# Eigenvector search with two interleaved pivot chains and kept pivots; layer norms of the last two layers applied by ScalarE

**Profiler page.** The page is one execution under the profiler, slowest core; times in us unless marked ns, Lnnn a source line. Parts: engine busy times, 40 slices in busy tenths (PEclk is TensorE's granted clock), DMA queues, the critical chain, the costliest instruction groups (busy, mean ns, idle before and its releaser), DMA issues.

```text
span 1940.0 us, 64642 instructions
## 1 busy us (share of the span) xinstructions
PE 1430.6 (74%) x26068; PEld 990.7 (51%) x26068; DVE 1460.0 (75%) x6422; ACT 790.2 (41%) x1851; POOL 607.1 (31%) x940
## 2 busy tenths in 40 slices
PE   4899999999999999868789999960000336666764
PEld 2777777777777777643334542220000225555554
DVE  2677776777776776788888888888888665877885
ACT  1666666666666666537344443320000001322232
POOL 2333333333333333327456554440000001121111
PEclk9999999999999999989889999985555657887887
DMA  2000000000000000000000000000000000001000
GB/s 91 5 15 15 16 15 15 15 15 15 15 16 15 15 15 10 4 1 1 1 0 1 1 1 0 1 0 1 0 0 11 1 0 22 22 22 43 22 22 22
DMA packets 32420, 24.45 MB, mean 13 GB/s; under 512 B 2544, under 2 KB 29072, under 8 KB 32144
## 3 DMA queue, kind: packets, MB, share of 16 engines
q1 hardware_dynamic: 32144, 20.55, 3.5%
HBM read 11.49 MB, written 4.19 MB: 8 GB/s over the span
## 4 chain that ended last, share of the span: by engine, by line
PE 40%; DVE 39%; issue 16%; POOL 2%; DMA 1%; SPq 1%; ACT 1%; POOLq 0%; DVEq 0%; ACTq 0%
DVE bank L835 11%; DVE arena L836 8%; PE bank L1364 6%; PE bank L1339 5%; PE bank L1371 4%; PE bank L1474 4%; PE bank L1487 3%; PE bank L1442 3%; DVE arena L915 3%; DVE rec L914 2%; PE bank L1345 2%; PE bank L1388 2%; PE bank L1426 2%; POOL rstd L432 2%; PE bank L1526 2%
## 5 line engine op out<-in xcount | busy, mean ns | idle before, releaser
L1608 PE MATMUL bank<-arena,wih 128*128 128x512 f32 (+1 forms) x504 | 296.5, 728 | 3.4 <-ACT arena L1245 2.5
L1245 ACT ACTIVATE arena<-bank,bias 128x512 f32<-128x512 f32 (+1 forms) x252 | 157.2, 635 | 214.2 <-PE bank L1614 191.1
L835 DVE RECIPROCAL bank<-arena 128x28 f32<-128x28 f32 x635 | 213.4, 336 | 21.7
L1204 ACT ACTIVATE arena<-bank,rinv 128x258 f32<-128x258 f32 x256 | 122.2, 477 | 261.3 <-PE bank L1364 147.2
L430 POOL TENSOR_TENSOR rstd<-mv,epsn 128x4 f32<-128x4 f32 x64 | 13.0, 204 | 575.8 <-DVE mv L660 575.8
L1608 PEld LDWEIGHTS bank<-arena,wih 128*128 128x128 f32 x504 | 97.8, 197 | 151.5 <-issue 138.2
L836 DVE SCALAR_TENSOR_TENSOR arena<-bank,cb,arena 128x28 f32<-128x28 f32 x635 | 156.9, 247 | 22.7
L1364 PE MATMUL bank<-framed 128*128 128x129 f32 x1024 | 164.6, 283 | 12.4 <-DVE framed L744 12.3
L1665 PE MATMUL bank<-ident,lo 128*128 128x128 f32 x4 | 1.2, 462 | 212.5 <-DVE ticked L945 212.5
L1364 PEld LDWEIGHTS bank<-framed 128*128 128x128 f32 x1024 | 139.6, 192 | 26.0 <-DVE framed L744 17.4
L456 POOL TENSOR_TENSOR U<-proj,al 128x256 f32<-128x256 f32 x128 | 94.0, 735 | 151.9 <-ACT al L1210 150.7
(11 more groups left out here) (399 smaller groups left out, 3416.0 us busy)
## 6 DMA issues: line engine op xcount, KB each, us to landing
arena<-in_x_dram SPq DMA_DIRECT2D x32, 256.0 KB, 3.4
arena<-arena SPq DMA_DIRECT2D x16, 256.0 KB, 2.3
out_dram<-arena SPq DMA_DIRECT2D x16, 256.0 KB, 2.3
arena<-arena SPq DMA_DIRECT2D x4, 128.0 KB, 2.4
adj_sb<-in_adj_dram SPq DMA_DIRECT2D x1, 256.0 KB, 3.8
w<-in_L_gnn_W_dram SPq DMA_DIRECT2D x1, 192.0 KB, 2.3
w<-in_L_gnn_W_dram SPq DMA_DIRECT2D x3, 64.0 KB, 2.1
theirs<-mine SPq DMA_DIRECT2D x10, 14.0 KB, 1.8
```

What stands on the lines that cost most here:

```text
L835: link(dve.reciprocal(rec_b, piv[:, t - 1, :]))
L1204: act.activation(vcopy[sp_][:, 0:ROW], rows[sp_], ACT.Copy, scale=rinv2[:, 0:1]).then_inc(lz_copy, 1)
L1245: act.activation(dst[s][:, 0, 0:M], gate_bank(s, g, t)[:, 0:M], f, bias=bias[:, c:c + 1]).then_inc(gates_sb[s], 1)
L1608: return pe.matmul(dst, wih[:, 4 * (p_ - 1) + g, :], window(i, s, p_, nbat, nw, t), start=True, stop=last)
```

**Starting point.**

- time, median of 3 runs: 1939.96 us (1937.82 to 1944.02)
- profiled execution, own time: 1942.12 us
- its span: 1940.0 us
- busy share: PE 74%, DVE 75%, ACT 41%, POOL 31%
- chain that ended last, by engine: PE 40%, DVE 39%, issue 16%, POOL 2%
- granted TensorE clock, mean: 0.879

**Task.**

```python
x = _layernorm(x + _L0_gnn_ref(x, L0_gnn_W, adj), axis=-1)      # masked attention, 4 heads
x = _layernorm(x + _L1_gnn_ref(x, adj, ...), axis=-1)           # two graph convolutions, then LSTMs over windows of 1..4 nodes
x = _layernorm(x + _L2_gnn_ref(x, adj, ...), axis=-1)           # spectral filter
x = _layernorm(x + _L3_gnn_ref(x, adj, L3_gnn_W, L3_gnn_a), axis=-1)   # additive attention
...
def _L2_gnn_ref(features, A, W1, b1, W2, b2):
    ...
    L_norm = d_inv_sqrt[:, None] * L * d_inv_sqrt[None, :]
    _, U = jnp.linalg.eigh(L_norm)
    agg = jnp.einsum('mn,bnd->bmd', U.T, features)
    h = jax.nn.relu(agg @ W1 + b1)
    out = h @ W2 + b2
    return jnp.einsum('nm,bmd->bnd', U, out)
```

**Patch.**

- Pivot steps: the 28 columns are split into two chains of 14, whose reciprocals and multiply-adds are issued in turn, each waiting only for its own chain. There are four passes instead of five.
- The pivots of the last pass are kept: the trial value nearest each eigenvalue is picked, its first 128 pivots are taken out of the pass by a mask, a product and a reduction, and only the other 128 steps are run at the final value.
- The two halves of the matrices in the eigenvector, sign and refinement stages are handled by one instruction of double width where there were two.
- The residual sum of the second norm is done by TensorE (through the identity) for sixteen units written out one by one, placed beside the eigenvector and refinement stages; ScalarE makes its sums and squares and applies the norm, GpSimd makes scale and shift. ScalarE also applies the third and fourth norm. The loops of the last two layers are written out.
- The adjacency matrix, the first block of `x` and one weight are loaded first, and half of the first unit's projections run before the Laplacian is done.

The core of the diff:

```diff
-        PASSES = 5
-        PER_C = 24
+        PASSES = 4
...
+            def plink(ins_):
+
+                P_.inc(ins_)
+                pool.wait_ge(P_.sem, P_.value())
+
+            def scale_and_shift(s, ready, out_sem, i, mv, rstd, shift):
+
+                pool.wait_ge(ready[s], i + 1)
+                plink(pool.tensor_tensor(rstd[s][:], mv[s][:, :, 1], epsn[:], ALU.add))
+                plink(pool.tensor_tensor(rstd[s][:], rstd[s][:], mhalf[:], ALU.pow))
+                plink(pool.tensor_tensor(shift[s][:], rstd[s][:], mv[s][:, :, 0], ALU.mult))
+                pool.tensor_tensor(shift[s][:], shift[s][:], minus[:], ALU.mult).then_inc(out_sem[s], 1)
+
+            def norm2(u):
+
+                sm_, rs_, sh_ = sums[u % 2], rstd2[u % 2], shift2[u % 2]
+                pool.wait_ge(sum2_sb, u + 1)
+                plink(pool.tensor_tensor(sm_[:], sm_[:], per_feature[:], ALU.mult))
+                plink(pool.tensor_tensor(sh_[:], sm_[:, 0:4], sm_[:, 0:4], ALU.mult))
+                plink(pool.tensor_tensor(rs_[:], sm_[:, 4:8], sh_[:], ALU.subtract))
+                plink(pool.tensor_tensor(rs_[:], rs_[:], epsn[:], ALU.add))
+                plink(pool.tensor_tensor(rs_[:], rs_[:], mhalf[:], ALU.pow))
+                pool.tensor_tensor(sh_[:], sm_[:, 0:4], rs_[:], ALU.mult).then_inc(r2, 1)
...
+            sp.dma_start(adj[:], ins["adj"].rearrange("(b p) n -> p b n", p=P)).then_inc(adj_w0_loaded, 16)
+            xd_ = ins["x"].rearrange("b (h p) d -> p (b h) d", p=P)
+            od_ = out.rearrange("b (h p) d -> p (b h) d", p=P)
+
+            sp.dma_start(xn[0], xd_[:, 0:4, :]).then_inc(x_in[0], 16)
+            sp.dma_start(w0[:], ins["L0_gnn_W"]).then_inc(adj_w0_loaded, 16)
+            for t, src in ((wg0[:], ins["L1_gnn_Wg0"]), (wg1[:], ins["L1_gnn_Wg1"]),
...
             def pivots(t0, t1):
 
+                updated, turned = [D.value(), D.value()], [0, 0]
                 for t in range(t0, t1):
-                    dve.wait_ge(D.sem, D.value())
-                    link(dve.reciprocal(rec_b, piv[:, t - 1, :]))
-                    D.inc(dve.scalar_tensor_tensor(piv[:, t, :], rec_b, cb[:, t:t + 1], piv[:, t, :], ALU.mult, ALU.add))
+                    for c, f in enumerate(CHAINS):
+                        dve.wait_ge(D.sem, updated[c])
+                        turned[c] = D.inc(dve.reciprocal(rec_b[:, f], piv[:, t - 1, f]))
+                    for c, f in enumerate(CHAINS):
+                        dve.wait_ge(D.sem, turned[c])
+                        updated[c] = D.inc(dve.scalar_tensor_tensor(piv[:, t, f], rec_b[:, f], cb[:, t:t + 1], piv[:, t, f],
+                                                                    ALU.mult, ALU.add))
...
+            def last_swap(n_):
+
+                last = piv[:, HALF - 1, :]
+                dve.wait_ge(D.sem, D.value())
+                link(dve.reciprocal(rec[LEFT, :], last[LEFT, :]))
+                link(dve.tensor_scalar(mine[LEFT, 0:F], rec[LEFT, :], b2[LEFT, HALF:HALF + 1], None, ALU.mult))
+                link(dve.tensor_copy(mine[RIGHT, 0:F], last[RIGHT, :]))
+                h = HALF // 2
+                link(dve.tensor_scalar(below[:], piv[:, h:2 * h, :], 0.0, None, ALU.is_lt))
+                link(dve.memset(below[RIGHT, h - 1, :], 0.0))
+                link(dve.scalar_tensor_tensor(below[:], piv[:, 0:h, :], 0.0, below[:], ALU.is_lt, ALU.add))
+                link(dve.tensor_tensor(below[:, 0:h // 2, :], below[:, 0:h // 2, :], below[:, h // 2:h, :], ALU.add))
+                dve.tensor_reduce(mine[:, F:2 * F], below[:, 0:h // 2, :].rearrange("p t f -> p f t"), AX.X, ALU.add).then_inc(swap_rdy, 1)
+                D.inc(dve.tensor_scalar(piv[:], piv[:], 1e38, -1e38, ALU.min, ALU.max))
+                dve.wait_ge(swapped, 32 * n_ + 32)
+                link(dve.tensor_tensor(mine[:], mine[:], theirs[:], ALU.add))
+
+            def nearest():
+
+                four = lambda t: t.rearrange("p (m g) -> p m g", g=G)
+                link(dve.tensor_scalar(idx4[:], idx4[:], 1.0, None, ALU.max))
+                link(dve.tensor_tensor(four(cntb[:]), four(gpts[:]), bc(idx4[:], G), ALU.is_equal))
+                link(dve.scalar_tensor_tensor(lo4[:], idx4[:], wid[:, 0:1], lo4[:], ALU.mult, ALU.add))
+                D.inc(dve.tensor_tensor(tpiv[:, :, HALF:NODES], ca[:, HALF:NODES].rearrange("p (o t) -> p o t", o=1).to_broadcast([P, 4, HALF]),
+                                        bc(lo4[:], HALF), ALU.subtract))
+                link(dve.tensor_tensor(piv[:], piv[:], cntb[:].rearrange("p (o f) -> p o f", o=1).to_broadcast([P, HALF, F]), ALU.mult))
+                D.inc(dve.tensor_reduce(tpiv[:, :, 0:HALF], piv[:].rearrange("p t (m g) -> p m t g", g=G), AX.X, ALU.add))
...
-            link(dve.scalar_tensor_tensor(lo4[:], wid[:, 0:1].to_broadcast([P, 4]), 0.5, lo4[:], ALU.mult, ALU.add))
-            D.inc(dve.tensor_tensor(tpiv[:], ca[:].rearrange("p (o t) -> p o t", o=1).to_broadcast([P, 4, NODES]),
-                                    bc(lo4[:], NODES), ALU.subtract))
-            for t in range(1, NODES):
+            nearest()
+            for t in range(HALF, NODES):
                 dve.wait_ge(D.sem, D.value())
-                link(dve.reciprocal(rec[:, 0:4], tpiv[:, :, t - 1]))
-                D.inc(dve.scalar_tensor_tensor(tpiv[:, :, t], rec[:, 0:4], cb[:, t:t + 1], tpiv[:, :, t], ALU.mult, ALU.add))
+                link(dve.reciprocal(rec_b[:, 0:4], tpiv[:, :, t - 1]))
+                D.inc(dve.scalar_tensor_tensor(tpiv[:, :, t], rec_b[:, 0:4], cb[:, t:t + 1], tpiv[:, :, t], ALU.mult, ALU.add))
...
-            def norm2_stats(i):
-                for s in range(2):
-                    dve.wait_ge(t_ps[s], i + 1)
-                    link(dve.tensor_tensor(y[s], t_b[s][:].rearrange("p (a b) -> p a b", b=P), x1[:, bass.ds(8 * i + 4 * s, 4), :], ALU.add))
-                    norm_stats(s, y[s], v2)
-
-            def norm2_apply(i):
-                for s in range(2):
-                    norm_apply(s, y[s], y[s], r2, i, y2)
...
-            norm2_stats(0)
-            norm2_apply(0)
+                    norm_stats(s, x3[i % 2][s], v4, st4, mv4)
+
             filter_bias(0)
             norm3_stats(0)
-            norm3_apply(0)
-            with dve.Fori(0, ITERS - 1) as i:
-                D.enter(i, PER_C)
...
+            own_scores(0)
+            for i in range(ITERS):
                 scores(0, i)
-                filter_bias(i + 1)
+                if i + 1 < ITERS:
+                    filter_bias(i + 1)
                 scores(1, i)
-                norm3_stats(i + 1)
+                if i + 1 < ITERS:
+                    norm3_stats(i + 1)
                 norm4_stats(i)
-                norm4_apply(i)
-                norm3_apply(i + 1)
-                D.leave(ITERS - 1)
-            for s in range(2):
-                scores(s, ITERS - 1)
-            norm4_stats(ITERS - 1)
-            norm4_apply(ITERS - 1)
+                if i + 1 < ITERS:
+                    own_scores(i + 1)
...
+            def sums2(u):
+
+                act.wait_ge(sum2_ps, u + 1)
+                for c in range(4):
+                    act.activation(unit(u)[:, c, :], ps[SUM_BANK[u]][:, c * P:(c + 1) * P], ACT.Identity,
+                                   accum_out=sums[u % 2][:, c:c + 1])
+                for c in range(4):
+                    j = act.activation(junk2[u % 2][:, c, :], ps[SUM_BANK[u]][:, c * P:(c + 1) * P], ACT.Square,
+                                       accum_out=sums[u % 2][:, 4 + c:5 + c])
+                j.then_inc(sum2_sb, 1)
+
+            def apply2(u):
+
+                act.wait_ge(r2, u + 1)
+                for c in range(4):
+                    j = act.activation(unit(u)[:, c, :], unit(u)[:, c, :], ACT.Identity, bias=shift2[u % 2][:, c:c + 1],
+                                       scale=rstd2[u % 2][:, c:c + 1])
+                j.then_inc(x2_sb, 1)
+
+            def apply3(s, i):
+
+                act.wait_ge(r3[s], i + 1)
+                for c in range(4):
+                    j = act.activation(x3[i % 2][s][:, c, :], y[s][:, c, :], ACT.Identity, bias=shift3[s][:, c:c + 1],
+                                       scale=rstd[s][:, c:c + 1])
+                j.then_inc(y3[s], 1)
+
+            def apply4(s, i):
+
+                act.wait_ge(r4[s], i + 1)
+                wait_from(act, stored[s], 16 * i)
+                for c in range(4):
+                    j = act.activation(x4[s][:, c, :], x3[i % 2][s][:, c, :], ACT.Identity, bias=shift4[s][:, c:c + 1],
+                                       scale=rstd4[s][:, c:c + 1])
+                j.then_inc(y4[s], 1)
...
+            def sum2(u):
+
+                if u == 0:
+                    for s in range(2):
+                        pe.wait_ge(hid[s], LSTM_HID)
+                        pe.wait_ge(gates_sb[s], GATES[LSTM_HID])
+                    pe.wait_ge(swap_rdy, PASSES + 1)
+                bank = ps[SUM_BANK[u]]
```

(192 more changed lines are left out.)

285 lines of the change are left out of this document (112 added, 173 removed).

**After the run.** Change in run time: -17.0%.

The changed kernel takes 1611.8 us (median of 4 runs, 1610.1 to 1613.6) against 1941.1 us (1937.8 to 1944.0): a ratio of 0.830, 95% interval 0.829 to 0.832.

The account below looks back on a forecast made before the run. Bounds: the wait for the adjacency matrix, VectorE's dependent pivot steps, and dependencies between engines in the last two layers' loop. Terms 18 + 101 + 52 + 13 + 18 + 65 + 5 = 272 us off, so 1668 us, range 1630 to 1710.

Parts of the forecast that it names:

- the worth of the two pivot chains: Pivot steps on VectorE: halves of dependent instructions overlap, 0.63 us a step against 0.65, 13 us off in four passes.
- the limit of the last layers: Last two layers' loop: about 10 us an iteration leave VectorE, TensorE's in-order chain then binds; 65 us off, 5 at entry.
- double width: Eigenvectors, signs and refinement: double-width instructions take 18 us off.
- Start: Before the first Lanczos product: matrix first in the queue and half of the projections earlier take 18 us off.
- Pass and kept pivots: Pivot stage: one pass of about 101 us goes; half of the final 255 steps remain, with 9 us for picking, 52 off.
- The 30 us for TensorE's chain: Last layers' loop: TensorE's in-order chain holds the period near 30 us, against 38.7 us an iteration.
- The LSTM has ended well before: Beside the pivot steps: the LSTM on TensorE ends well before VectorE's chain, which bounds the time there; no size given.
- The way to a slower kernel: Pivot steps: halves don't overlap and cost as much as the whole, adding 332 us, 2013 us in all; slower 0.02.

**Why it became faster, and why by more than forecast.**

**The main cause is the shorter chain of dependent pivot steps on VectorE: 197 of the 332 us by which the profiled span shrank** (144 in the passes, 53 in the final pivots). Adding one pass to the changed kernel cost 92 us, so this chain did set the end of its stage. Of the rest, 89 us came from the last two layers, 28 from eigenvectors, signs and refinement, 19 from the start. The dropped pass, the two chains and the norms were put back one at a time; the shares of the kept pivots, the double width and the start are read from the stretches only.

**Two steps of the prediction failed: the worth of the two pivot chains, 13 us forecast and 46 measured, and the limit of the last layers, where 70 us were forecast from taking work off VectorE and 89 came, most of it because TensorE no longer waited 9 us an iteration behind the norms and own scores in VectorE's queue.** A third term, double width, was 10 us too small. Either of the first two alone would have left the time within the range; together they took it out.

**Start: right.** The prediction took 18 us off for loading the matrix first and doing half of the first projections early; the first Lanczos product moved from 41.0 to 22.2 us.

**Pass and kept pivots: right.** It counted 101 us for the dropped pass and 52 us for the half of the final steps that was no longer needed. In the kernel before a pass took 101 to 103 us behind the longer first one, and of the 144 us saved in the passes 98 are left beside the 46 of the two chains; the final steps shrank by 53 us with the picking included.

**Two chains: the right mechanism, mis-sized.** The prediction split each dependent instruction into two halves that overlap, took 84 ns off for each of the four, priced a step at 0.63 us against 0.65, and so 13 us for four passes. It had the wait of about 35 ns between dependent instructions gone already, and rightly; what it had wrong was mainly the length of the halves. It priced them at 245 and 235 ns, and they took 229 and 227: 48 ns a step. The overlap was 88 ns an instruction where it had 84: 16 ns more. A step took 0.56 us; with a single chain put back it took 0.65 us again and the kernel 1666.6 us instead of 1611.8. Some 46 us of that are the steps. Four instructions would be 2 x (229 + 227) = 912 ns end to end; they take 0.56 us because each starts some 140 ns behind the last.

The Trainium skill's page "VectorE: DVE Perf Modes", in the section "The DRAIN you can't avoid", says that the next operation does not start until the pipeline is empty and that chaining without semaphores doesn't avoid this. The same section adds that a next operation that is not held starts earlier. By the first rule alone two chains would cost 0.91 us a step (estimate, from the 229 and 227 ns), more than one chain's 0.65; the trace disagrees with it and agrees with the addition: the instructions start some 140 ns apart.

**The last layers: wrong in the reason, and mis-sized.** The prediction saw some 10 us of work leave VectorE in each iteration, held TensorE's in-order chain to be the next limit near 30 us, and took 70 us off. It was 26.3 us an iteration instead of 39.2, and 89 us in all. VectorE's load was not what bound. In the kernel before, VectorE finished the statistics and application of the fourth norm of one iteration before it applied the third norm of the next and formed the own scores (what a node's own features add to its attention scores), and only then could TensorE begin to transpose: TensorE stood still some 9 us in every iteration. Taking the second norm out of the loop took some 6 us of work off VectorE in each iteration, but with the other two norms still applied by VectorE the iteration took 37.4 us and the kernel 1688.6. Letting ScalarE apply them, but releasing TensorE only behind VectorE's own scores, took 31.6 to 32.7 us, and 1653.7 in all, with no engine's instructions added. So of the 12.9 us saved in an iteration 1.8 came from taking the second norm out and writing out the loops, about 11 from ScalarE applying the norms, and 5 to 6 of those 11 from releasing TensorE before the own scores. Writing out the loops alone, in the kernel before, gave at most 0.6 us an iteration and left the kernel's time the same (ratio 0.999, interval 0.997 to 1.001).

The 30 us for TensorE's chain, for which the prediction gives no working, were too many. TensorE does work through its queue in order and is now the busiest engine of the loop, but its work for an iteration came to 22.5 us (135.0 / 6) at a granted clock of 0.95, where it had been 26.2 us at 0.83 with eight more transposes, and its longest wait left is 3 us for the exponentials. Not all of the gain is the loop's steady part: the first iteration became 6 us longer (32.6 instead of 26.4), with the second norm's sums of two units, 3.5 us, still in TensorE's queue there.

**Double width and refinement: under-sized.** 18 us were forecast and 28 came, most of them from VectorE. On the chain of waits from the exchange of the final pivots to the end of the refinement VectorE's instructions fell from 82 to 57 us: two of 256 columns, before, against one of 512 in the changed kernel:

```profile
1536.14 0.44 DVE arena L1006
1536.60 0.44 DVE arena L1006
...
1307.07 0.70 DVE arena L1074
```

TensorE's own products there fell from 35 to 28 us, and the sums of the second norm on that chain put 7 back. A product of the signs' stage that took 651 ns a matmul takes 392, and the transposes behind it 286 instead of 435 ns, in a stretch with the higher granted clock (0.74 instead of 0.51, where 1.00 is 2.4 GHz and 0.50 is 1.2 GHz). The Trainium skill's page "TensorE: Matmul & The Clock Gate", section "What's actually happening", says that the throttled state is the default and activity releases it. The trace agrees: the granted clock was 0.61 in the refinement before, where TensorE was busy 32 of 80 us, and 0.86 in the changed kernel, where the sums of the second norm keep it busy 45 of 63 us. Whether the shorter products come from the sums between them alone was not tried by itself.

**"The LSTM has ended well before": true of the kernel before, all but used up after.** TensorE idled 212 us behind the LSTM. Now the last hidden state comes at 1279.7 us and TensorE is through with two sums behind it at 1286.4, where VectorE's next request is served at 1290.5. With a pass fewer still, the kernel took 1617.4 us, no less, because TensorE's next work waited for the LSTM.

**The way to a slower kernel** that the prediction named, halves that don't overlap, did not come about; the 140 ns between starts exclude it.

**What to carry to other kernels.**

A chain of short dependent instructions on one engine can be split by columns into two chains issued in turn, and the gain is read from the start-to-start distance of independent instructions, not from their durations. Before counting the work that leaves a busy engine, find the instruction that the next engine waits for and what stands ahead of it in the queue: here the place of one release was worth 5 to 6 us an iteration and the second norm's work, taken out, less than 2. And when a chain is shortened by 200 us beside another of known end, compare the two new ends, since the next step of the same kind may be worth nothing.

**What the runs showed of the hardware that was not expected.**

- Two independent VectorE instructions that each wait on a semaphore, but stood idle for nothing, overlapped as much as ones with no wait: 14 columns of reciprocal (229 ns) and of multiply-add (227 ns) started some 140 ns apart in the 508 steps, 88 ns saved each, where the 128-column instructions of the kernel before that followed one another without a wait saved 84. Halving the columns from 28 to 14 took the reciprocal from 336 to 229 ns, but the multiply-add only from 247 to 227.
- The Lanczos stage, with the same 256 steps in all kernels, took 801 to 812 us in their profiles. In the changed kernel TensorE's two wide products of a step took 0.73 us from the first step on (23 us); with the single chain they still took 1.23 us at 44 us. The granted clock doesn't tell them apart (0.94 and 1.00 from 20 to 50 us). That covers a part of the difference, 6 us after 25 steps; what sets it stays open, and differences below some 10 us between two of these kernels are not read as effects of their edits.
